# A two-layer vision tower: the period of its software pipeline laid out anew, and five normalisations on GpSimd

## The edit

It has four parts, all in the layout of the period.

1. The closing part holds only scores, exponentials and weighted sums of the eight-head attention, with trig's projection and silu. Scores are made in 16 quarters (two of the four head groups of one image and key part, two PSUM banks) with three sets of banks in rotation, and the weighted sums of an image are issued two quarters after its last scores.
2. The rest of that attention (transposes `o4`, division `on`, transposes `onT`, product `wo`, residual and statistics `y4`) is done in ticks 0 to 2 of the next period. All embeds are done in ticks 22 to 26, and one chunk earlier.
3. The apply step of five norms (x1, x2, x3, x4 and the fifth norm, with its gain and offset) is GpSimd's. `x2T` gets a second buffer, which GpSimd copies at the end of the period.
4. The ticks of the steps come from a table, and nearly all are changed. The last twelve index steps of DVE also get new ticks, split into step and wrap.

```diff
-STEP_TICKS = (1, 4, 8, 9, 12, 13, 17, 18, 21, 23, 25, 27)
+STEP_TICKS = (2, 2, 5, 8, 9, 12, 14, 16, 19, 21, 24, 25)
+WRAP_TICKS = (2, 2, 7, 9, 11, 14, 15, 17, 19, 24, 24, 27)
+AT = dict(
+    o4=0, on=0, onT=1, wo=1, y4=2, t5=6, tT=10, glog=10, gexp=10, goh=11, run=11, x3=3, hb3=3, x3T=6, q3=6, s3=6, v3a=7, v3b=8,
+    mask3=7, e3=8, p3=10, pT3=11, oT=12, o3=12, y3=13, lny=13, h3=13, ln4=14, x4=17, x4T=18, x4b=27, q4=18, k4=19, v4=20, s4=21,
+    qm=30, h0=2, bn1=3, x1=3, x1T=7, hb=14, zg=8, cross=10, pT=13, attn=15, h1=18, x2=21, x2T=21, emb0=22, emb1=23, emb01=25,
+    emb2=25, emb3=26, emb23=30, h2=0, bn3=0, hold=2)
...
+SETS = 3
+QUARTERS = tuple((i, t, h) for i in range(IMGS) for t in range(2) for h in range(2))
+PV_AT = {4 * i + 3 + PV_BEHIND: i for i in range(IMGS)}        # PV_BEHIND = 2
...
+        score_ps = (psum[:, 4:6, :], psum[:, 6:8, :], psum[:, 2:4, :])
...
+            def normal(src, name, c, sem, steps, dst):           # GpSimd
+                need(pool, sem, steps, "rstd" + name, c)
+                take_waits(pool, pool_waited)
+                for t in range(NT):
+                    i = nc.gpsimd.tensor_scalar(dst[:, t], src[:, t], mv[name][:, t, 0:1], rstd[name][:, t:t + 1],
+                                                ALU.subtract, ALU.mult)
+                i.then_inc(sem, 1)
...
+            def next_angles(c):                                  # GpSimd
+                need(pool, f_act, FRONT_ACT, "x2Tb", c)
+                need(pool, t_dve, TRIG_DVE, f"k{NI - 1}", c - 1)
+                take_waits(pool, pool_waited)
+                nc.gpsimd.tensor_copy(x2T[:, :], x2T_next[:, :]).then_inc(f_pool, 1)
...
+                if tick == AT["t5"]:                             # GpSimd
+                    nc.gpsimd.tensor_tensor(t_tok, z_tok[:, :, :], g5_row..., ALU.mult).then_inc(r_pool, 1)
+                    nc.gpsimd.tensor_tensor(t_tok, t_tok, b5_row..., ALU.add).then_inc(r_pool, 1)
...
-            def back_end(c, trig_c, fill):                       # PE
-                for i in range(IMGS):
-                    scores(0, i, c)
-                    if i:
-                        weighted(i - 1, c, trig_c)
-                    else:
-                        fill(0)
-                    scores(1, i, c)
-                    if i == 0:
-                        fill(1)
-                weighted(IMGS - 1, c, trig_c)
-                ... transposes o4, fill(2), transposes onT, fill(3), product wo
+            def back_end(c, trig_c, embed_c, trigs):             # PE
+                for n in range(len(QUARTERS) + PV_BEHIND + 1):
+                    if n < len(QUARTERS):
+                        scores(n, c, trig_c, embed_c)
+                    if n == len(QUARTERS) and trigs:
+                        trig_end(trig_c, embed_c)
+                    if n in PV_AT:
+                        weighted(PV_AT[n], c, trig_c)
...
-                        a.activation(p4[...], bk[0:n, :, 0:2 * N], ACT.Exp, ...)    # ACT
+                        a.activation(p4[...], score_ps[n % SETS][0:rows_t, :, 0:2 * N], ACT.Exp, ...)
```

More of the change, by code:

```diff
@@ L293, in vit_tower @@
         bk = psum[:, 4:8, :]
+        score_ps = (psum[:, 4:6, :], psum[:, 6:8, :], psum[:, 2:4, :])
+        pv_ps = [psum[:, b, 0:2 * N].rearrange("p (g k) -> p g k", g=2) for b in range(2)]
         fr_tok = fr[0:TT].rearrange("p a b -> p (a b)")[:, 0:NT * D]
@@ L561, in route @@
             def route(tick, c):
-                if tick == 9:
+                if tick == AT["y4"]:
+                    ln(r_dve, ROUTE_DVE, "5", EPS, c, r_pool, ROUTE_POOL)
+                    normal(y_tok, "5", c, r_pool, ROUTE_POOL, z_tok)
+                if tick == AT["t5"]:
+                    need(pool, r_pool, ROUTE_POOL, "z5", c)
+                    nc.gpsimd.tensor_tensor(t_tok, z_tok[:, :, :], g5_row[0:TT].unsqueeze(1).to_broadcast([TT, NT, D]),
+                                            ALU.mult).then_inc(r_pool, 1)
+                    need(pool, r_pool, ROUTE_POOL, "g5", c)
+                    nc.gpsimd.tensor_tensor(t_tok, t_tok, b5_row[0:TT].unsqueeze(1).to_broadcast([TT, NT, D]),
+                                            ALU.add).then_inc(r_pool, 1)
+                if tick == AT["run"]:
                     need(pool, r_dve, ROUTE_DVE, "run", c)
@@ L579, in body @@
                         route(tick, i - 2)
+                    if backs and tick == AT["h2"]:
+                        trig_end(i - 1)
+                    if backs and tick == AT["bn3"]:
+                        ln(n_dve, NORM_DVE, "3", EPS, i - 1, n_pool, NORM_POOL)
+                    if backs and tick == AT["x3"]:
+                        need(pool, r_dve, ROUTE_DVE, "y4", i - 2)
+                        take_waits(pool, pool_waited)
+                        normal(h2_tok, "3", i - 1, n_pool, NORM_POOL, x3_tok)
+                    if trigs and tick == AT["hold"]:
+                        hold(i)
                     if backs:
@@ L708, in stats, with embed_out @@
                 i.then_inc(sem_d, 1)
[L710 to L723, removed]
+            def embed_out(k, c):
+                if k == 0:
+                    need(dve, f_pe, FRONT_PE, "attn", c - 1)
+                    v.tensor_copy(h0T[:, :, 0:2],
+                                  addend[:, 0:2].unsqueeze(1).to_broadcast([D, IMGS, 2])).then_inc(e_dve, 1)
+                if True:
                     need(dve, e_pe, EMB_PE, f"emb{2 * k + 1}", c)
@@ L874, in y4_stats @@
                 stats(y_tok, "5", c, r_dve, ROUTE_DVE)
[L875 to L888, removed]
             def route(tick, c):
+                if tick == AT["on"]:
+                    softmax_end(c)
+                if tick == AT["y4"]:
+                    y4_stats(c)
                 gmax, gsum, gemax, grec, gsmax = (gs[:, i] for i in range(5))
@@ L942, in _, with body @@
             dve.wait_ge(su_dve, SU_DVE)
-            def body(i, fronts=True, trigs=True, backs=True, routes=True):
+            def body(i, embeds=True, fronts=True, trigs=True, backs=True, routes=True):
                 for tick in range(TICKS):
-                    if fronts and tick == 2:
-                        embed_out(i + 1)
                     if routes:
                         route(tick, i - 2)
+                    if backs and tick == AT["bn3"]:
+                        norm_stats(i - 1)
                     if backs:
@@ L953, in body @@
                         front(tick, i + 1)
+                    for k in range(2):
+                        if embeds and tick == AT[f"emb{2 * k}{2 * k + 1}"]:
+                            embed_out(k, i + 2)
                     for g in range(KB, NI):
@@ L956, in body @@
                             trig_steps(i, g)
-                        if trigs and tick == STEP_TICKS[g - KB] + 1:
+                        if trigs and tick == WRAP_TICKS[g - KB]:
                             trig_wrap(i, g)
@@ L962, in body @@
                         trig_wrap(i + 1, g)
[L963 to L971, removed]
+            for k in range(2):
+                embed_out(k, 0)
             body(-1, trigs=False, backs=False, routes=False)
@@ L976, in _ @@
             body(2)
-            with dve.Fori(3, CHUNKS - 1) as i:
+            with dve.Fori(3, CHUNKS - 2) as i:
                 body(i)
-            body(CHUNKS - 1, fronts=False)
-            body(CHUNKS, fronts=False, trigs=False)
-            body(CHUNKS + 1, fronts=False, trigs=False, backs=False)
+            body(CHUNKS - 2, embeds=False)
+            body(CHUNKS - 1, embeds=False, fronts=False)
+            body(CHUNKS, embeds=False, fronts=False, trigs=False)
+            body(CHUNKS + 1, embeds=False, fronts=False, trigs=False, backs=False)
             need(dve, r_dve, ROUTE_DVE, "run", CHUNKS - 1)
@@ L1163, in pv_out @@
                 need(act, b_pe, BACK_PE, f"pv_{i}", c)
[L1164 to L1179 removed]
+                a.activation(o4T[:, :, N * i:N * i + N], pv_ps[i % 2], ACT.Copy).then_inc(b_act, 1)
@@ new lines, in back_end, with exp_out @@
+            def back_end(c, trigs):
+                def exp_out(n):
+                    i, t, h = QUARTERS[n]
+                    rows_t = QS[t][1]
+                    need(act, b_pe, BACK_PE, f"st{n}", c)
+                    if i >= 2:
+                        need(act, b_pe, BACK_PE, f"pv_{i - 2}", c)
+                    a.activation(p4[i % 2][0:rows_t, t, 2 * h:2 * h + 2].rearrange("p j g k -> p j (g k)"),
+                                 score_ps[n % SETS][0:rows_t, :, 0:2 * N], ACT.Exp,
+                                 scale=float(HD) ** -0.5).then_inc(b_act, 1)
+                for n in range(len(QUARTERS) + PV_BEHIND + PV_LATE + 1):
+                    if n < len(QUARTERS):
+                        exp_out(n)
+                    if n == len(QUARTERS) and trigs:
+                        trig_end(c + 1)
+                    if n - PV_LATE in PV_AT:
+                        pv_out(PV_AT[n - PV_LATE], c)
@@ L1195, in body @@
```

(69 more changed lines are left out.)

260 lines of the change are left out of this document (119 added, 141 removed).

## The program it belongs to

```python
h0 = concat(cls, patches @ W + b) + pos_emb                      # "embed"
h1 = h0 + attn0(layernorm(h0))                                   # norm 1
x2 = layernorm(h1)                                               # norm 2
theta = x2[..., None, :] / (1 + abs(W)) + B_param                # 64 rows, table index
h2 = h1 + silu(cos(theta).sum(-1) @ pc.T + sin(theta).sum(-1) @ ps.T)
x3 = layernorm(h2)                                               # norm 3
h3 = h2 + layernorm(x3 + softmax(q3 @ k3.T) @ v3) * gamma + beta
x4 = layernorm(h3)                                               # norm 4
y4 = x4 + (softmax(q4 @ k4.T / 4) @ v4) @ Wo + bo                # eight heads of 16
t5 = layernorm(y4) * g + b                                       # norm 5
out = y4-and-experts(t5)                                         # top-1 of 8 experts
```

## Where the time went without the edit

| what | value |
|---|---|
| median of 3 runs | 2974.18 us (2973.42 to 2976.98) |
| profiled execution, its own time / its span | 2978.41 / 2976.7 us |
| busy over the span: PE, DVE, ACT, POOL | 74%, 66%, 56%, 19% |
| mean granted clock of PE | 0.80 |
| one period (first to last of four `L854`, 1016.8 to 1498.4, over 3) | 160.5 us |
| its closing part, first scores to first sine of the next ticks | 1142.6 to 1183.8, 41.2 us |
| ACT exponential of one score block (L1173), page | 1133 ns mean, x128 |
| ACT sine (L1106), page | 2135 ns mean, x512 |
| share of the chain that ended last: PE, DVE, issue, ACT, POOL | 39%, 22%, 13%, 12%, 6% |

### One profiled run, no edit

One profiled execution on the slowest core, in us unless ns is written; L12 is line 12 of the kernel. 1 busy time (PEld: TensorE's weight loads), 2 busy tenths in 40 slices (PEclk: granted clock), 3 DMA queues, 4 the chain that ended last, 5 costly groups with the idle time before them and its releaser, 6 DMA issues.

```text
span 2976.7 us, 55819 instructions
## 1 busy us (share of the span) xinstructions
PE 2217.6 (74%) x20869; PEld 1467.2 (49%) x20869; DVE 1968.8 (66%) x4229; ACT 1670.2 (56%) x1521; POOL 557.0 (19%) x483
## 2 busy tenths in 40 slices
PE   3677787868777787877786877778787876745697
PEld 3444454535454544545453545454454534333587
DVE  2477878685858586877858585858677786632233
ACT  0285666665647475656656565747465665611233
POOL 0011121211212120302121121212030302010244
PEclk8687888887968787878878797878787886855799
DMA  7403031303030302203130303030211100020774
GB/s 94 57 7 42 13 44 13 43 3 49 9 49 9 46 12 29 29 13 45 13 43 4 49 9 49 9 47 12 31 27 13 21 1 9 1 77 32 199 241 140
DMA packets 166492, 121.72 MB, mean 41 GB/s; under 512 B 40343, under 2 KB 157015, under 8 KB 166224
## 3 DMA queue, kind: packets, MB, share of 16 engines
q1 hardware_dynamic: 122256, 88.94, 19.1%
q10 hardware_dynamic: 29632, 14.62, 1.9%
q0 software_dynamic: 14336, 14.46, 1.8%
HBM read 95.64 MB, written 23.02 MB: 40 GB/s over the span
## 4 chain that ended last, share of the span: by engine, by line
PE 39%; DVE 22%; issue 13%; ACT 12%; POOL 6%; DMA 5%; SPq 2%; DVEq 0%; POOLq 0%; ACTq 0%
PE psum L1371 7%; ACT trig_buf L1106 7%; PE psum L1306 6%; DVE kbuf L774 6%; PE psum L1480 5%; PE psum L1494 4%; POOL rstd L517 3%; DVE m L841 3%; DMA out_dram<-attn_room,tail_ids 3%; ACT trig_buf L1173 3%; PE psum L1326 3%; DVE kbuf L782 2%; PE psum L1291 2%; DVE bn L702 2%; DMA patches<-in_x_dram 2%
## 5 line engine op out<-in xcount | busy, mean ns | idle before, releaser
L1106 ACT ACTIVATE trig_buf<-kbuf 128x2320 f32<-128x2320 int16 x512 | 1067.9, 2135 | 140.6 <-PE psum L1371 108.8
L1371 PE MATMUL psum<-trig_buf,trig_w 128*32 128x290 f32 x8192 | 693.3, 467 | 142.8 <-ACT trig_buf L1106 92.4
L774 DVE TENSOR_SCALAR kbuf<-x2T,lut_s,lut_b 128x580 int16<-128x580 f32 x1024 | 553.6, 603 | 52.1 <-issue 45.2
L1371 PEld LDWEIGHTS psum<-trig_buf,trig_w 128*32 128x32 f32 x8192 | 237.9, 120 | 450.3 <-ACT trig_buf L1106 183.8
L784 DVE TENSOR_SCALAR kbuf<-kbuf 128x4640 int16<-128x4640 int16 x256 | 350.8, 1370 | 8.8
L1306 PE MATMUL psum<-patches,patch_w 96*128 96x143 f32 x1024 | 265.4, 427 | 50.2 <-DMA patches<-in_x_dram 39.1
L1306 PEld LDWEIGHTS psum<-patches,patch_w 96*128 96x128 f32 x1024 | 232.8, 271 | 82.0 <-DMA patches<-in_x_dram 43.4
L1173 ACT ACTIVATE trig_buf<-psum 73x1160 f32<-73x1160 f32 (+1 forms) x128 | 145.0, 1133 | 188.2 <-PE psum L1480 188.1
L514 POOL TENSOR_SCALAR ve<-mv 116x5 f32<-116x5 f32 x80 | 29.7, 371 | 1176.9 <-DVE mv L707 1176.9
L841 DVE TENSOR_REDUCE m<-psum 73x8 f32<-73x1160 f32 (+1 forms) x128 | 173.6, 1356 | 94.9 <-PE psum L1462 94.9
L1480 PE MATMUL psum<-qk_room 32*73 32x145 f32 (+1 forms) x2048 | 151.5, 438 | 112.6 <-ACT trig_buf L1173 109.9
(11 more groups left out here) (298 smaller groups left out, 3367.0 us busy)
## 6 DMA issues: line engine op xcount, KB each, us to landing
patches<-in_x_dram SPq DMA_DIRECT2D x192, 143.0 KB, 4.4
patches<-in_x_dram SPq DMA_DIRECT2D x192, 142.3 KB, 6.0
expert_rows<-pad_rows SPq DMA_DIRECT2D x58, 129.0 KB, 3.0
trig_buf<-expert_rows SPq DMA_DIRECT2D x29, 258.0 KB
trig_buf<-in_L_ffn_W_dram ACTq DMA_DIRECT2D x29, 256.0 KB, 3.9
trig_buf<-in_L_ffn_W_dram SPq DMA_DIRECT2D x29, 256.0 KB
trig_w<-expert_rows SPq DMA_DIRECT2D x10, 258.0 KB
trig_w<-in_L_ffn_W_dram ACTq DMA_DIRECT2D x10, 256.0 KB
```

The source lines that it names most:

```text
L774: i = v.tensor_scalar(kbuf[:, b, 1, j], x2T[:, :], lut_s[:, n:n + 1], lut_b[:, n:n + 1], ALU.mult, ALU.add)
L1106: a.activation(trig_buf[:, g % 2, cs], kbuf[:, g % KB, cs], ACT.Sin, bias=MINUS_PI, scale=FROM_LUT).then_inc(t_act, 1)
L1371: i = mm(acc_ps[32 * j:32 * j + 32, half, 0:HALF], trig_w[:, at:at + 32], trig_buf[:, g % 2, cs, j, HALF * half:HALF * half + HALF], start ...
```

## Forecast, written ahead of the run

Time was taken as mostly periods of 160.5 us: closing part 17 us less, ticks 6.5 us more, so 10.5 us less a period, 158 us over about fifteen; predicted 2815 us, 2715 to 2925 in 8 cases of 10.

## Timing with the edit

New time over old: 1.085, so slower.

| | before | after |
|---|---|---|
| median | 2973.8 us (4 runs) | 3225.05 us (4 runs, 3222.59 to 3226.45) |
| ratio | | 1.085, 95% interval 1.0836 to 1.0865 |
| span of the profiled execution | 2976.7 us | 3224.7 us |
| busy: PE, DVE, ACT, POOL | 74%, 66%, 56%, 19% | 75%, 56%, 52%, 32% |
| mean granted clock | 0.80 | 0.75 |

The account below looks back on a forecast made before the run.

Parts of the forecast that it names:

- The closing part falls from 41.2 to 24 us: Closing part of a period: 20 us of PE work stays, ACT's 9 us runs under it; 17 us less.
- Three embeds and some transposes, 17 us of PE work, move into the ticks, and these grow by only 5 to 8 us: Ticks, 119 us before: PE work from the closing part lands where PE is busy 19.3 of 30 us; growth taken as 6.5.
- The norms taken from DVE are worth 8 us a period: DVE in the ticks: norms at 1.4 us each leave, against 4 us of division, residual and statistics coming in.
- Start and experts are unchanged: Outside the periods: the time of the start and the experts was claimed to stay the same.
- Way to the other side: Head of ticks: longer relays, slower GpSimd norms hold PE's and DVE's queues; ticks over 17 us longer, near 3010 us; slower 0.10.

## Afterwards

### Why the prediction was wrong

The forecast was 2815 us, a period 10.5 us shorter; the kernel took 3225.05 us, 251 us more than before, and a period became 13.4 us longer. Two halves of the change each made the kernel slower. The layout alone, with the norms left on DVE, took 3142.06 us, 168 us more than before. The norms on GpSimd alone, in the old layout, took 3253.28 us, 279 us more. Together they cost 251 us and not the sum, so the loss can't be split exactly between them. The main single cause in the changed kernel is the form of the norms on GpSimd: with each norm on GpSimd as two wide operations instead of five narrow ones, and the new layout untouched, the kernel took 3052.55 us, 172 us less.

Means of eight periods of the middle, in us. "Ticks" runs from the first sine of a period to the end of its last; the clock is the granted one.

| kernel | closing part | ticks | PE busy / idle in the ticks | clock of the ticks |
|---|---|---|---|---|
| before | 42.2 | 119.1 | 91.2 / 27.8 | 0.88 |
| changed | 25.8 | 148.9 | 116.0 / 32.9 | 0.79 |
| new layout, norms on DVE | 25.9 | 146.8 | 117.9 / 28.9 | 0.78 |
| old layout, norms on GpSimd | 42.3 | 136.4 | 94.1 / 42.3 | 0.82 |
| new layout, wide norms on GpSimd | 25.9 | 137.9 | 110.4 / 27.6 | 0.84 |
| new layout, fifth norm behind x3 | 25.9 | 143.1 | 113.3 / 29.8 | 0.82 |
| new layout, wide norms, most of three embeds left out | 25.7 | 131.8 | 103.9 / 27.9 | 0.80 |
| old layout, most of three embeds left out | 37.6 | 122.4 | 90.4 / 32.0 | 0.83 |

The steps of the prediction, one by one:

- *The closing part falls from 41.2 to 24 us.* Right: it took 24.9 us in one middle period. Exponentials now run under scores.
- *Three embeds and some transposes, 17 us of PE work, move into the ticks, and these grow by only 5 to 8 us.* This step failed. The ticks grew by 29.8 us, and by 27.7 us with the norms left on DVE. Even with the wide norms, the best case, PE is busy 19.1 us more in the ticks and these are 18.9 us longer: the moved work is added in full or nearly so, and PE's idle time there (27.8 and 27.6 us) is not filled. The forecast took as the place of the embeds the stretch from 1240 to 1270 us, with PE busy 19.3 of 30 us. But sines 22 to 26 start between 1272.8 and 1284.6 us, where PE makes scores, DVE reduces them and PE waits for the result. With embeds in between, DVE waits 4.7 us twice for scores, the next index comes late, and ACT stands 9.1 us for it. With most of the embeds left out this wait of ACT fell from 11.6 to 2.4 us a period (both kernels with wide norms).
- *The norms taken from DVE are worth 8 us a period.* This step failed too. On GpSimd one norm of five narrow operations took 3.9 to 8.5 us, 30.3 us a period in all, against 1.7 us for one on DVE (5 x 343 ns; the forecast's 1.4 us is the time with overlaps). PE and DVE, in order, stood behind them: 8.2 us of PE and 11.5 us of DVE for one norm. In the old layout DVE had 8.5 us a period less to do in the ticks, and these grew by 17.4 us. The idea of using GpSimd was not wrong in itself: in the new layout the kernel with wide norms there is 90 us faster than the one with the norms on DVE.
- *Start and experts are unchanged.* This failed as well: the first sine starts 33.5 us later, as PE makes eight embeds ahead of it instead of five, and waits 31 us for their images instead of 20.5. Fifteen periods took 177 us more, the last ticks and all behind them 37 us.
- *Way to the other side: longer relays (engines that wait for each other in turn) and slower norms hold the in-order queues and the ticks grow by more than 17 us, 3010 us.* The mechanism is what happened, with 29.8 us for more than 17, and the time came out 215 us above its figure. It was given a chance of 0.10. No duration of a norm on GpSimd had been worked out, though the trace before showed GpSimd taking 1.5 to 2.6 us for one operation over 116x640 and so gave a scale.

**The order on GpSimd.** In the changed kernel the fifth norm (7.8 us) stands ahead of the norm x3 that PE waits for. With the fifth norm put behind x3 the kernel took 3147.01 us, 78 us less, and PE's hold for x3 fell from 8.2 to 3.3 us, though x3 itself now took 7.9 us instead of 4.8.

**Two engines in each other's way.** The same five narrow operations took 3.9 us while DVE stood and 7.8 us beside DVE's index steps; made wide, a norm took 2.9 to 4.0 us and DVE's four index steps 5.3 us instead of 2.0 to 2.4. The Trainium skill, page "GPSIMD Engine Reference", section "Specifications", says that GpSimd's way into SBUF is shared with VectorE and that they contend when a DVE instruction runs in a 2-port mode or has two SBUF inputs. The traces agree with such a contention and show that either side may be the one to wait; which port mode the index steps ran in was not measured. The same page of the Trainium skill, section "Elementwise — side-by-side cycle accounting", makes an addition of two tensors of 2048 columns 1.96 times as slow on GpSimd as on DVE; here a norm was 1.7 to 5 times as slow (2.9 us wide and 3.9 to 8.5 us narrow, against 1.7 us).

**The other 79 us.** With the wide norms 79 us are left against the kernel before. In the profiled executions, whose spans differ by 77 us, 33 us lie ahead of the first sine, 26 us in the fifteen periods and 18 us behind. The place of the embeds is the dear part: leaving out most of the three moved ones was worth 97 us in the new place (2955.23 us) and 35 to 39 us in the old one (2938.96 us), so the move costs about 60 us, and the rest of the layout gains part of that back. In the closing part the embeds were cheaper: one stood behind the transposes, where PE has to wait for the division on DVE, and one behind the next transposes, where it waits for ACT.

**The clock.** In every other kernel of the table PE's clock is lower in the ticks than before. Rows of one piece of work, the four products that make q of the one-head attention, before and after:

```profile
L1391 PE MATMUL psum<-xT,wqq 128*128 128x290 f32 x4 | 1.2, 434 | 0.0
```

```profile
L1432 PE MATMUL psum<-xT,wqq 128*128 128x290 f32 x4 | 2.3, 730 | 0.9 <-ACT xT L1095 0.9
```

They take 2.3 us instead of 1.2. The granted clock over them is 0.50, 1.2 GHz, and 1.00, 2.4 GHz, before. Before, PE had worked nearly without a break ahead of them; after, they stand behind the 8.2 us that PE waits for x3. The holds of 4.2 us (norms on DVE) and 2.7 us (wide norms) are followed by the same 2.3 us. How much of the longer ticks the clock makes is left open, but the periods of one kernel bound it. With the norms on DVE the ticks of one period took 151.4 us at 0.75 with PE busy 122.3 us, and of another 143.6 us at 0.81 with PE busy 114.5. With the fifth norm behind x3 it was 142.3 us at 0.81 (PE busy 114.8) and 140.5 us at 0.88 (105.8). So 8 to 9 us of PE's time went with 2 to 8 us of ticks, and the stretches at the higher clock are still over 20 us longer than the 119.1 us of before.

### What to carry to other kernels

Before work is moved off an engine, price it on its new engine beside what runs there: here 8 us of DVE work became 30 us on GpSimd, in front of two in-order engines. Idle time of an in-order engine is not room: look at what ends each gap before you put work in. Here embeds put between scores and their reductions delayed DVE, and through it ACT. Read the row of the very ticks where the work will stand. Price the start as well when something is done one chunk earlier (33 us here). Put the norm that a queue waits for first, and try few wide operations in place of many narrow ones on GpSimd (172 us here).

### What the hardware showed that was not expected

- One narrow operation (116x128, two scalars per partition) on GpSimd took 0.78 us at best and up to 2.40 us beside DVE; a wide one (116x640, two inputs) took 1.25 us at best. Five times the elements cost only 1.6 times the time; a wide norm needs two such operations.
- GpSimd and DVE slow each other in both directions, and by the form of the operation: narrow operations were themselves stretched (7.8 against 3.9 us), wide ones stretched DVE (5.3 against 2.0 us for four index steps).
- Taking away some 10.8 us of PE work a period lowered the mean granted clock of the ticks from 0.84 to 0.80 in one layout and from 0.88 to 0.83 in the other, and PE's busy time fell by only 7 us a period in both.
